# A three-stage transformer kernel: another order of the work of all engines

**Profile.** One profiled execution on the slowest core, in us unless ns is written; L12 is line 12 of the kernel. 1 busy time (PEld: TensorE's weight loads), 2 busy tenths in 40 slices (PEclk: granted clock), 3 DMA queues, 4 the chain that ended last, 5 costly groups with the idle time before them and its releaser, 6 DMA issues.

```text
span 1850.4 us, 65192 instructions
## 1 busy us (share of the span) xinstructions
PE 1587.5 (86%) x25111; PEld 1141.1 (62%) x25111; DVE 1075.9 (58%) x2953; ACT 603.5 (33%) x1141; POOL 627.3 (34%) x928
## 2 busy tenths in 40 slices
PE   3368899999999999999999999999997489988894
PEld 2256666666666666666666666666665356656553
DVE  2256777777767777777777767777774422222221
ACT  1123333343333333333433333333333133332331
POOL 2332333343333333333433333333333223333333
PEclk9689999999999999999999999999998699999998
DMA  8500001100000000010000000000100023333331
GB/s 300 201 17 18 26 26 34 32 24 24 24 24 24 30 24 24 24 38 29 24 24 24 24 27 27 24 24 24 42 10 11 24 50 50 60 51 54 54 49 19
DMA packets 65468, 76.13 MB, mean 41 GB/s; under 512 B 10220, under 2 KB 62316, under 8 KB 64876
## 3 DMA queue, kind: packets, MB, share of 16 engines
q1 hardware_dynamic: 44160, 38.16, 7.1%
q0 software_dynamic: 13440, 16.93, 5.3%
q10 hardware_dynamic: 7820, 20.35, 3.0%
HBM read 54.30 MB, written 31.74 MB: 46 GB/s over the span
## 4 chain that ended last, share of the span: by engine, by line
PE 61%; DVE 12%; DMA 10%; issue 9%; POOL 4%; ACT 2%; POOLq 1%; SPq 0%; DVEq 0%; ACTq 0%
DMA out<-ctxs,where 9%; PE R L691 6%; PE R L674 6%; PE R L764 4%; PE G L714 4%; PE R L772 4%; POOL eb L548 4%; PE R L681 3%; PE R L789 3%; PE R L1044 3%; DVE recB L1385 3%; DVE recA L1351 3%; PE R L847 3%; PE R L1058 3%; PE R L668 2%
## 5 line engine op out<-in xcount | busy, mean ns | idle before, releaser
L548 POOL TENSOR_SCALAR eb<-eb 128x512 f32<-128x512 f32 x128 | 188.7, 1490 | 251.0 <-ACT eb L1150 250.9
L629 POOL DMA_INDIRECT out<-ctxs,where x72 | 111.7, 1552 | 254.5 <-issue 228.7
L1319 DVE TENSOR_REDUCE minA<-G 128x4 f32<-128x1024 f32 x128 | 150.8, 1220 | 44.0 <-PE G L717 40.6
L1132 ACT ACTIVATE pT<-G,mask_col 128x512 f32<-128x512 f32 x256 | 155.1, 689 | 26.6 <-PE G L745 26.6
L1044 PE MATMUL R<-W,kT 128*128 x288 | 137.5, 610 | 13.2 <-ACT kT L1225 9.8
L681 PE MATMUL R<-ctxs,Wk 128*128 128x512 f32 x256 | 139.8, 629 | 1.7 <-DVE bo_b L1277 0.9
L1058 PE MATMUL R<-W,pT 128*128 x576 | 132.0, 382 | 9.8 <-DVE pT L1549 9.8
L691 PE MATMUL R<-Wv,ctxs 128*128 128x256 f32 x512 | 134.3, 386 | 0.0
L1058 PEld LDWEIGHTS R<-W,pT 128*128 128x128 f32 x576 | 108.0, 190 | 35.6 <-issue 22.6
L1549 DVE COPY pT<-G 128x512 f32<-128x512 f32 x72 | 47.9, 687 | 118.8 <-PE G L1052 118.8
L1150 ACT ACTIVATE eb<-R 128x512 f32<-128x512 f32 x128 | 75.7, 595 | 90.6 <-PE R L818 44.2
(11 more groups left out here) (219 smaller groups left out, 3451.4 us busy)
## 6 DMA issues: line engine op xcount, KB each, us to landing
ctxs<-in_ctx SPq DMA_DIRECT2D x64, 256.0 KB, 2.9
sorted_rows<-in_empty_row ACTq DMA_DIRECT2D x1, 9360.0 KB
xs<-sorted_rows SPq DMA_DIRECT2D x72, 130.0 KB, 2.1
W<-in_L_ffn_w ACTq DMA_DIRECT2D x2, 4096.0 KB, 52.2
x_in<-in_x SPq DMA_DIRECT2D x32, 128.0 KB, 2.3
out<-result SPq DMA_DIRECT2D x32, 128.0 KB, 2.7
mask_u<-in_mask_BxS_bf SPq DMA_DIRECT2D x32, 64.0 KB, 3.1
out<-ctxs,where POOLq DMA_INDIRECT x72, 3.8
```

The costliest lines, as they stand in the source:

```text
L548: pool.tensor_scalar(eb[r][:, :], eb[r][:, :], 1.0, None, ALU.min).then_inc(*pool_["B"].tick(f"t{w}{r}"))
L629: pool.indirect_dma_start(out, bass.IndirectOffsetOnAxis(ap=where[v][:, 0:1], axis=0), ye[v][:, :], None, bounds_check=B * SQ - 1, oob_is_ ...
L1132: act.activation(pT[:, c, k, :, :], G[:, :, k * P:(k + 1) * P], ACT.Exp, bias=mask_col[:, kh, b:b + 1], scale=-1.0).then_inc(*act_["A"].ti ...
L1319: dve.tensor_reduce(minA[:, c, g, :], G[:, g, :].rearrange("p j (b k) -> p j b k", b=2), AX.X, ALU.min).then_inc(*dve_["A"].tick(f"mx{c}{' ...
```

**Timings so far.**

| what | value |
|---|---|
| time, median of 3 (lowest to highest) | 1856.73 us (1852.19 to 1857.0) |
| profiled execution: its time, its span | 1852.49 us, 1850.4 us |
| busy PE, DVE, ACT, POOL over the span | 86%, 58%, 33%, 34% |
| PE busy, from 500 to 900 us | 368.68 of 400 us, granted clock 1.00 |
| DVE busy, from 500 to 900 us | 286.48 of 400 us |
| PE busy, from 1520 to 1850 us (experts) | 279.76 of 330 us |

**Reference program.**

```python
x = x + _L0_xattn_ref(_layernorm(x), ctx_1024, ctx_1024, mask, Wq, bq, Wk, bk, Wv, bv, Wo, bo)   # softmax(q k) v, 16 heads
x = x + _L0_attn_ref(_layernorm(x), w_qkv, proj_matrix, w_out, b_out)
x = x + _L0_ffn_ref(_layernorm(x), ln1_w, c_attn_w, c_proj_w, ln2_w, router_w, w1, w2)

# inside _L0_attn_ref; _elu1(x) = where(x > 0, x + 1, exp(x))
q_proj = _elu1(jnp.einsum('bhnd,hdf->bhnf', q, proj_matrix))
k_proj = _elu1(jnp.einsum('bhnd,hdf->bhnf', k, proj_matrix))
kv = jnp.einsum('bhnf,bhnd->bhfd', k_proj, v)
z = 1.0 / (jnp.einsum('bhnf,bhf->bhn', q_proj, k_proj.sum(axis=2)) + 1e-08)
out = jnp.einsum('bhnf,bhfd->bhnd', q_proj, kv) * z[..., None]
# inside _L0_ffn_ref: causal softmax attention, then the experts
rw, sel = jax.lax.top_k(softmax(xf @ router_w), 2); rw = rw / rw.sum(-1)
h = gelu(einsum('nc,ecf->enf', xf, w1e)); y = sum over the two of rw * einsum('enf,efc->nec', h, w2e)
```

**Patch.** Every engine gets another order of the same steps. On PE the value matmuls of the context (`a_values`) move from the head of the turn to its end, to tile n+1, between the last attention steps of A and the projections and query/key steps of C; more steps stand between `b_attend` and `b_project`, and between `a_attend` and `a_project`; `d_x_t` and `d_route` move from the next turn's head to this turn's end. DVE, ACT, POOL and the DMA queue are put in orders to match, the turns of DVE and ACT are cut at another place, and the banks of R are shared in another order. No operation is added or removed. Left out below are the tables of step names, which follow from the orders shown, and the DMA queue.

```diff
-        1: ["rs4", "sum", "cp", "tag", "next"],
...
-
-
-
-GROUPS = [("C.xT4", (3,), 1), ("A.v0", (0,), 0), ("C.rt", (1,), 1), ("C.S", (4,), 0), ("B.xT", (3,), 0),
-          ("A.v1", (2,), 0), ("B.qk", (1,), 0), ("A.mT0", (0,), 0), ("C.rk", (3,), 1), ("C.mT", (0,), 0),
-          ("A.S1", (4,), 0), ("B.kp", (0, 1), 0), ("B.v", (2,), 0), ("C.v", (3,), 0), ("B.qp", (2, 3), 0),
-          ("C.ST", (4,), 0), ("B.kv", (0, 1), 0), ("A.ST0", (4,), 0), ("B.ao", (1,), 0), ("C.PV", (2, 3), 0),
-          ("A.mT1", (0,), 0), ("A.k0", (0,), -1), ("B.w", (1,), 0), ("A.ST1", (4,), 0), ("A.xT", (2,), -1),
-          ("A.PV0", (3,), 0), ("A.q", (2,), -1), ("C.w", (2,), 0), ("A.S0", (4,), -1), ("C.xT", (0,), -1),
-          ("A.k1", (1,), -1), ("C.qk", (0,), -1), ("A.w", (2,), 0)]
+LAST_OF_CTX = "v0"
+
+
+
+GROUPS = [("C.S", (4,), 0), ("B.xT", (2,), 0), ("B.qk", (1,), 0), ("C.rk", (2,), 1), ("A.mT0", (0,), 0),
+          ("C.mT", (0,), 0), ("A.S1", (4,), 0), ("B.kp", (0, 1), 0), ("C.v", (3,), 0), ("B.v", (2,), 0),
+          ("B.qp", (2, 3), 0), ("C.ST", (4,), 0), ("B.kv", (0, 1), 0), ("A.ST0", (4,), 0), ("B.ao", (1,), 0),
+          ("C.PV", (2, 3), 0), ("A.mT1", (0,), 0), ("A.k0", (0,), -1), ("A.ST1", (4,), 0), ("B.w", (1,), 0),
+          ("A.xT", (0,), -1), ("A.PV0", (3,), 0), ("A.q", (0,), -1), ("C.w", (2,), 0), ("A.S0", (4,), -1),
+          ("A.k1", (0,), -1), ("C.xT", (2,), -1), ("C.qk", (1,), -1), ("A.v1", (2,), -1), ("A.w", (3,), 0),
+          ("C.xT4", (2,), 0), ("A.v0", (3,), -1), ("C.rt", (2,), 0)]
...
@@ -603,21 +600,21 @@
                     fold_expert_norms()
                     pool.wait_ge(rows_cleared, 16)
                     pool.sem_inc(pool_wait_taken, 1)
+                A(a_masks)
+                C_(c_rstd)
+                C_(d_sum, late=1)
                 C_(d_rstd, late=1)
                 B_(b_rstd)
-                C_(d_sum, late=1)
                 C_(d_copy, late=1)
                 A(a_add_bias)
                 B_(b_cap, "k", 0)
                 B_(b_cap, "k", 1)
+                B_(b_add_bias)
                 B_(b_cap, "q", 0)
                 B_(b_cap, "q", 1)
+                C_(c_keep)
                 A(a_rstd, late=-1)
-                C_(c_keep)
-                B_(b_add_bias)
                 C_(d_tag, late=1)
-                A(a_masks, late=-1)
-                C_(c_rstd, late=-1)
                 C_(d_send, late=1)
 
             in_turns(pool, turn)
@@ -963,25 +960,20 @@
                     pe.wait_ge(weights_in, 16 * NW)
                 if isinstance(n, int) and n == FIRST["C"]:
                     pe.wait_ge(folded, 2 * C)
-                C_(d_x_t, late=1)
-                A(a_values, 0, 0)
-                C_(d_route, late=1)
-                A(a_values, 0, 1)
                 C_(c_scores)
                 B_(b_x_t)
-                A(a_values, 1, 0)
+                A(a_values, 0, 1)
                 B_(b_query_key, 0)
+                C_(d_rank, late=1)
+                B_(b_query_key, 1)
                 A(a_max_t, 0)
-                B_(b_query_key, 1)
-                C_(d_rank, late=1)
                 B_(b_query_key, 2)
-                A(a_values, 1, 1)
+                C_(c_max_t)
                 B_(b_query_key, 3)
-                C_(c_max_t)
                 A(a_scores, 1)
                 B_(b_key_features)
+                C_(c_value)
                 B_(b_value)
-                C_(c_value)
                 B_(b_query_features)
                 C_(c_scores_t)
                 B_(b_kv, 0)
@@ -993,37 +985,42 @@
                 B_(b_attend, 0)
                 C_(c_attend, 0)
                 B_(b_attend, 1)
+                B_(b_attend, 2)
                 A(a_max_t, 1)
-                B_(b_attend, 2)
+                B_(b_attend, 3)
                 C_(c_attend, 1)
-                B_(b_attend, 3)
+                A(a_keys, 0, 0, late=-1)
                 C_(c_attend, 2)
-                A(a_keys, 0, 0, late=-1)
+                A(a_keys, 0, 1, late=-1)
                 C_(c_attend, 3)
+                A(a_scores_t, 1)
                 B_(b_project)
-                A(a_scores_t, 1)
                 A(a_x_t, late=-1)
                 A(a_less_max, 1)
                 A(a_attend, 0, 0)
+                A(a_attend, 0, 1)
                 A(a_query, late=-1)
-                A(a_attend, 0, 1)
                 A(a_attend, 0, 2)
-                A(a_keys, 0, 1, late=-1)
+                C_(c_project)
                 A(a_attend, 0, 3)
-                C_(c_project)
                 A(a_attend, 1, 0)
                 A(a_scores, 0, late=-1)
                 A(a_attend, 1, 1)
+                A(a_keys, 1, 0, late=-1)
+                A(a_attend, 1, 2)
                 C_(c_x_t, late=-1)
-                A(a_keys, 1, 0, late=-1)
+                A(a_attend, 1, 3)
                 C_(c_query_key, 0, late=-1)
-                A(a_attend, 1, 2)
+                A(a_values, 1, 0, late=-1)
                 C_(c_query_key, 1, late=-1)
-                A(a_attend, 1, 3)
+                A(a_values, 1, 1, late=-1)
+                A(a_project)
                 C_(c_query_key, 2, late=-1)
+                C_(d_x_t)
+                C_(c_query_key, 3, late=-1)
+                A(a_values, 0, 0, late=-1)
+                C_(d_route)
                 A(a_keys, 1, 1, late=-1)
-                C_(c_query_key, 3, late=-1)
-                A(a_project)
 
             in_turns(pe, turn)
             pe.wait_ge(experts_in, 32)
@@ -1187,12 +1184,26 @@
 
             def turn(n):
                 A, B_, C_ = steps_at(n)
+                A(a_keys, 0)
+                A(a_x_t)
+                A(a_exp, 1, 0, late=1)
+                A(a_exp, 1, 1, late=1)
+                A(a_exp, 1, 2, late=1)
+                A(a_exp, 1, 3, late=1)
+                C_(c_x_t)
                 A(a_values, 1)
+                C_(d_x_t, late=1)
+                C_(c_query_key)
+                B_(b_x_t)
+                A(a_keys, 1)
+                A(a_values, 0)
+                C_(c_max_t)
+                B_(b_query_key)
+                C_(d_gate, late=1)
                 B_(b_exp, "k", 0)
-                C_(d_gate, late=1)
                 B_(b_exp, "k", 1)
+                C_(c_value)
                 B_(b_value)
-                C_(c_value)
                 B_(b_exp, "q", 0)
                 B_(b_exp, "q", 1)
                 C_(c_exp, 0)
@@ -1203,20 +1214,6 @@
                 A(a_exp, 0, 1)
                 A(a_exp, 0, 2)
                 A(a_exp, 0, 3)
-                A(a_x_t, late=-1)
-                A(a_exp, 1, 0)
-                A(a_exp, 1, 1)
-                A(a_exp, 1, 2)
-                A(a_exp, 1, 3)
-                A(a_keys, 0, late=-1)
-                C_(c_x_t, late=-1)
-                C_(c_query_key, late=-1)
-                A(a_keys, 1, late=-1)
-                C_(d_x_t)
-                A(a_values, 0, late=-1)
-                B_(b_x_t, late=-1)
-                B_(b_query_key, late=-1)
-                C_(c_max_t, late=-1)
 
             in_turns(act, turn)
             with act.Fori(0, BLOCKS // ESLOTS) as i:
@@ -1507,40 +1504,40 @@
                 A, B_, C_ = steps_at(n)
                 if isinstance(n, int) and n == FIRST["C"]:
                     dve.wait_ge(weights_in, 16 * NW)
-                A(a_stats)
-                A(a_max_parts, 1, late=1)
-                B_(b_features, "q", 0, late=1)
-                B_(b_features, "q", 1, late=1)
-                A(a_norm)
-                C_(d_gate, late=2)
-                A(a_max_t, 1, late=1)
-                B_(b_out, late=1)
-                C_(c_out, late=1)
-                A(a_query)
-                B_(b_residual, late=1)
-                C_(c_stats)
-                C_(c_residual, late=1)
-                C_(c_norm)
-                A(a_max, 0, 0)
-                A(a_max, 0, 1)
-                C_(d_stats, late=1)
-                A(a_out, late=1)
-                C_(d_norm, late=1)
+                B_(b_features, "k", 0)
+                C_(d_gate, late=1)
+                B_(b_features, "k", 1)
+                A(a_stats, late=-1)
                 C_(c_base)
-                C_(c_query)
-                A(a_residual, late=1)
-                B_(b_stats)
-                A(a_max_parts, 0)
-                B_(b_norm)
-                C_(d_top, late=1)
-                C_(c_max)
-                A(a_max_t, 0)
-                C_(c_max_parts)
-                C_(d_place, late=1)
-                A(a_max, 1, 0)
-                A(a_max, 1, 1)
-                B_(b_features, "k", 0)
-                B_(b_features, "k", 1)
+                B_(b_features, "q", 0)
+                B_(b_features, "q", 1)
+                A(a_max_parts, 1)
+                A(a_norm, late=-1)
+                A(a_max_t, 1)
+                B_(b_out)
+                C_(c_out)
+                A(a_query, late=-1)
+                B_(b_residual)
+                C_(c_stats, late=-1)
+                C_(c_residual)
+                C_(d_stats)
```

(80 more changed lines are left out.)

**Outcome.** Faster: a run takes 3.5% less time than it did.

| | before | after |
|---|---|---|
| median (us) | 1856.67 (1852.19 to 1857.0, 4 runs) | 1790.51 (1787.13 to 1792.42, 4 runs) |
| ratio, 95% interval | | 0.9647 [0.9626, 0.9668] |
| profiled execution: its time, its span (us) | 1852.49, 1850.4 | 1790.01, 1788.2 |
| one turn in the middle of the loop (us) | 42.33 | 40.16 |
| of it, TensorE's waits (us) | 3.28 | 1.56 |

The kernel is 66 us faster. A turn is taken from TensorE's timeline, from the start of `b_key_features` to its next start (703.57 to 745.90 us before, 722.75 to 762.91 after). Its waits are the idle times that the timeline names within these bounds.

A forecast was written before the change was run, and what follows sets the result against it. TensorE was taken to bound the loop over tiles; 1.9 us of waits gained less 0.8 us taken back gives 1.1 us a turn, over 31 turns about 34 us, so 1823 us, range 1797 to 1848 us.

The forecast's parts named there:

- the 0.8 us a turn: At the turn's head: VectorE's series from A's reciprocal to C's maximum, with fewer value matmuls covering it, costs 0.8 us.
- the two waits of 1.2 and 0.7 us: TensorE's waits ahead of B's projection (1.2 us, should go) and A's (0.7 us, mostly covered); 1.9 us a turn counted.
- The other two of 0.6 us: TensorE's waits at `b_attend` for query features and at `b_query_features` for a bank: both stay, 0.6 us each.
- A's part: Ahead of `a_project` on TensorE: the value matmuls now stand there and cover most of its 0.7 us wait.
- matmuls in front of B's projection: Half a key product (1.05 us), the scores of `a_scores_t` and an attention step ahead of `b_project` remove its 1.2 us.
- the ends as zero: Start and end of the loop over tiles: no gain or loss counted there.

**Why the prediction was right in its direction and wrong in its size.**

Forecast were 34 us less, 1823 us with a range of 1797 to 1848 us; 66 us less were measured, 1790.5 us. The step that failed is the 0.8 us a turn that the prediction took back for VectorE's series at the turn's head: it measured 0. Two terms were left out beside it, shorter steps on TensorE and a later start of the loop.

**The main cause.** TensorE sets the turn of this loop, and in the kernel before it stood still for VectorE's reciprocals of 256 columns, 1.75 us each: 1.2 us ahead of B's projection and 0.7 us ahead of A's, in each turn. A third such wait lay hidden behind the first: A's transpose used a PSUM bank that is free only when C's reciprocal and product are done. The change puts other matmuls in front of both projections and gives the transpose another bank. The waits in a turn fell from 3.28 to 1.56 us, its steps by another 0.45 us, so the turn from 42.33 to 40.16 us, and the kernel from 1856.67 to 1790.51 us. It is shown by making only this in the old kernel: four steps of TensorE moved, two groups given another bank and one copy of ScalarE moved gave a turn of 39.82 us and 1776.68 us, with all other engines in the old order. The orders of VectorE, GpSimd and the DMA queue, and the move of the value matmuls to the turn's end, are not needed for the gain of the turn.

**Right: the two waits of 1.2 and 0.7 us go, together 1.9 us a turn.** Neither is left in the trace after. The other two of 0.6 us, for B's query features and for a bank that a value copy has to leave, were forecast to stay, and they did (0.65 and 0.69 us). For A's part the step was also right as a separate one: with two query/key products of C moved behind the last attention steps, the old kernel took 1825.43 us, a turn shorter by 0.91 us.

**In part luck: that matmuls in front of B's projection are enough.** The prediction counted three that the new order puts there: half a key product, the next scores and an attention step. With the scores alone in front, the old kernel took 1854.99 us (ratio 0.9984): the wait of 1.2 us went and one of 1.0 us for the bank came at the next step. The half key product covers most of that too: in the old kernel with four steps and the bank moved, C's product was done 0.2 us behind the transpose's start. But even with all three in front the bank matters: with it alone moved back, the changed kernel waited 0.42 us a turn at the transpose and took 1812.29 us, which costs a third of its gain. The prediction left out the bank table for that step; the change happened to move the bank as well.

**Wrong: 0.8 us a turn taken back at the turn's head.** This is the term that put the forecast too high, by 25 us over 31 turns. The worry was that the value matmuls, once gone from the head, would leave VectorE's series from A's reciprocal to C's maximum uncovered. In the trace after, both steps that this series releases are ready 0.6 to 0.9 us before TensorE comes to them; the loss is 0. That the series is about as long as the work beside it was read rightly (10.4 us against 11.05 us), but no row said that it costs 0.8 us. Of the four value steps, two went in front of A's projection and one in front of the router's product, all still beside the series, and one stayed at the head, so the series had as much TensorE work beside it as it needed.

**Left out: TensorE's steps became shorter.** Taken from one start to the next, less the waits, the steps of a turn sum to 39.05 us before and 38.60 after, with the same matmuls. C's query/key products, 2.33 us before and 1.88 after, make as much alone; the changes of the other steps cancel. In the old order they alternate with attention steps, which load 32 columns of weights:

```profile
730.94 0.64 PE L772 MATMUL R<-pT,ones_p 128*32 128x128 f32 x16
731.51 0.71 PE L863 MATMUL R<-xTC,Wattn 128*128 128x128 f32 x4
732.15 0.64 PE L772 MATMUL R<-pT,ones_p 128*32 128x128 f32 x16
732.73 0.71 PE L863 MATMUL R<-xTC,Wattn 128*128 128x128 f32 x4
```

Here (the old kernel's TensorE timeline) a product and an attention step take 0.54 to 0.64 us each, start to start. In the changed kernel products that follow weights of 128 columns take 0.45 us (the one at 713.20 in its chain of waits). Moving two of the products away from the attention steps in the old kernel made its steps 0.23 us a turn shorter. The Trainium skill, "TensorEngine Tiling (Array Packing)", section "Key Properties", says that changing the tiling mode drains TensorE; the trace agrees in its direction with these numbers, but no run here shows that the drain is the cause.

**Left out: the start of the loop.** The prediction counted the ends as zero. GpSimd's mask for tile 1 had come behind the fold of the experts' norm into W1, 21.2 us, and TensorE waited 23.75 us for it where the old order waited 11.78 us, later. With the mask put ahead of the fold the changed kernel took 1782.27 us, 8 us less.

**The sum with the terms as measured.** Waits 3.28 - 1.56 = 1.72 us, steps 0.45 us, so 2.17 us a turn instead of 1.1; 31 turns give 67 us. The start takes about 10 us of that (5.9 us lost by tile 2, where two turns had already won 4.4), and about 4 us are won in the drain behind the last tile (10.8 us behind tile 28, of which three turns make 6.6), whose cause stays open. That is 61 us against 62.2 us between the spans of the two profiled executions; the medians lie 66 us apart.

**What to carry to other kernels.**

A wait that is covered can come back at the next step that hangs on the same engine, and a PSUM bank is such a dependence even where no data is: before counting a covered wait as won, look up what the steps behind it wait for, banks included. A time read from one order's waits can be too low for what a step blocks; the second reciprocal here was ready 0.1 us before it was needed, and so stood in no list of waits. And a reorder for the steady turn has to be read in the first turn too, where a long step that runs once can get in front of a short one that others wait for.

**What the runs showed of the hardware.**

The same 128x256 tile takes VectorE 1.75 us for a reciprocal and 0.42 us for a product or a sum. The Trainium skill, "VectorE: DVE Perf Modes", section "First, the fixed hardware budget", says that the reciprocal is an iterative divide with a repeat count; the trace agrees that it is the slow one, by a factor of 4.2.

Not expected: the same matmuls take TensorE 38.4 us a turn in the old kernel with four of its steps moved, 38.6 us in the changed one and 39.05 us in the old one, by their order and their banks alone, at a granted clock of 1.00 in the middle of all three.
